# Layer 1 with every product 64 by 64, row halves on different sums, and two of five output products on GpSimd

## What was changed

Every product of layer 1 in the steady rounds is 64 rows by 64 columns. A projection is split into two halves over the 128 input channels; the second half is added to the first in the same PSUM bank two steps later. In each of the five steps of a round (`pair_round`) the lower row half of the array works on one sum and the upper row half on another. The rounds before pair 4 and after the last pair stay as they were. For pairs with `on_pool`, ScalarE copies q with its bias to SBUF (`q_copy`) and GpSimd multiplies it by the ratio; the other o are formed by VectorE as before. `ev` and `o` get two buffers each. The copies and additions of the last product move to one step later for the upper row half, and the places of the two tiles of an odd pair are swapped in them.

```diff
@@ -63,6 +63,7 @@
 LAG = 5
 LAG_1 = 3
 LAST = 2
+OPENING = 4
 HEAD = LAG + 3
 STATS_FROM, STATS_TO = HEAD, TILES - 2
 STAT = 9
@@ -137,7 +138,7 @@
 
         e = sbs("e0 e1", TILE)
         vv = sbs("v0 v1", TILE)
-        ev, o = sbs("ev o", TILE)
+        ev, o, q_copy = sbs("ev0 ev1", TILE), sbs("o0 o1", TILE), sb("q_copy", TILE)
         rec, ratio = sbs("rec0 rec1", TILE), sbs("ratio0 ratio1", TILE)
         ys = sbs("ys0 ys1", TILE)
 
@@ -167,10 +168,10 @@
         relu_ready, k_ready, tanh_ready, ff_ready, x1_ready = sems("relu_ready k_ready tanh_ready ff_ready x1_ready")
 
         qkv_ready, bias_done, bias_ready = sems("qkv_ready bias_done bias_ready")
-        kb_done, vb_done, qb_done, den_done, num_done, ob_done = sems(
-            "kb_done vb_done qb_done den_done num_done ob_done")
-        e_ready, v_ready, ev_ready, rec_ready, ratio_ready, o_ready, ys_ready, y_ready, last_y_ready = sems(
-            "e_ready v_ready ev_ready rec_ready ratio_ready o_ready ys_ready y_ready last_y_ready")
+        k_half, v_half, q_half, kb_done, vb_done, qb_done, den_done, num_done, ob_done = sems(
+            "k_half v_half q_half kb_done vb_done qb_done den_done num_done ob_done")
+        e_ready, v_ready, ev_ready, q_ready, rec_ready, ratio_ready, o_ready, ys_ready, y_ready, last_y_ready = sems(
+            "e_ready v_ready ev_ready q_ready rec_ready ratio_ready o_ready ys_ready y_ready last_y_ready")
 
         GN_DVE = 4
 
@@ -245,6 +246,18 @@
 
         def pair_on(p, lag, pairs):
             return lag <= p < pairs + lag
+
+        def on_pool(p, pairs):
+
+            return p % 5 in (1, 3) and 3 <= p < pairs - 4
+
+        def copies_before(b, p, pairs):
+
+            return b * sum(on_pool(i, PAIRS) for i in range(PAIRS)) + sum(on_pool(i, pairs) for i in range(p))
+
+        def rounds_before(b):
+
+            return b * (PAIRS - OPENING)
 
         def pair_wait(eng, sem_, b, count, each=1):
 
@@ -500,21 +513,106 @@
                         last = one(dst[to, :], exp_b[at, :], x[at, :])
                     return last
 
+                def free_query(p):
+
+                    if on_pool(p - 1, pairs):
+                        pe.wait_ge(q_ready, copies_before(b, p, pairs))
+                    else:
+                        need(o_ready, p)
+
                 def query(p):
 
-                    need(o_ready, p)
+                    free_query(p)
                     project(q_bank, 0, b, p, p % 2 == 1).then_inc(qb_done, 1)
 
+                def row_half(r):
+                    return slice(r * IC, (r + 1) * IC)
+
+                def free_output(p, r):
+                    need(ys_ready, (p - 1) * 2 + r + 1, 2)
+
+                def last_half(p, r, dst):
+
+                    for to in (row_half(0), row_half(1)):
+                        last = one(dst[to, :], wm_t[row_half(r), to], o[p % 2][row_half(r), :])
+                    last.then_inc(ob_done, 1)
+
                 def last_product(p, banks=(bank[0], bank[1])):
 
                     need(o_ready, p + 1)
+                    for r in range(2):
+                        if banks[r] is bank[r]:
+                            free_output(p, r)
+                        last_half(p, r, banks[r])
+
+                def mix_half(dst, x, p, r):
+
+                    return one(dst[row_half((r + p) % 2), :], exp_b[row_half(r), :], x[row_half(r), :])
+
+                def project_half(dst, which, p, r):
+
+                    w = qkv_g[(b + p // PAIRS) % 2][row_half(r), which * IC:(which + 1) * IC]
                     for h in range(2):
-                        if banks[h] is bank[h]:
-                            need(ys_ready, (p - 1) * 2 + h + 1, 2)
-                        half = slice((h + p) % 2 * IC, ((h + p) % 2 + 1) * IC)
-                        for to in (slice(0, IC), slice(IC, C)):
-                            last = one(banks[h][to, :], wm_t[half, to], (ev if p == pairs - 1 else o)[half, :])
-                        last.then_inc(ob_done, 1)
+                        to = row_half((h + p) % 2 if which == 0 else h)
+                        last = mm(dst[to, :], w, tile_at(b * TILES + p * 2 + h)[row_half(r), :], start=r == 0, stop=r == 1)
+                    return last
+
+                def second_mix(p):
+
+                    mix_half(num_bank, ev[p % 2], p - 2, 1).then_inc(num_done, 1)
+                    mix_half(den_bank[(p - 1) % 2], e[(p - 1) % 2], p - 1, 1).then_inc(den_done, 1)
+
+                def second_output(p):
+
+                    free_output(p, 1)
+                    last_half(p, 1, bank[1])
+
+                def pair_round(p):
+
+                    first = p == OPENING
+                    if images > 1 and p == 6:
+                        free_output(p - 4, 0)
+                        group_norm(b + 1, 1, bank[0])
+                    if images > 1 and p == 9:
+                        free_output(p - 4, 0)
+                        pe.wait_ge(gn_dve, (norms_before(b + 1, 1) + 1) * GN_DVE)
+                        biases(bank[0], b + 1)
+                    if p == PAIRS:
+                        pe.wait_ge(qkv_ready, b + 2)
+
+                    need(e_ready, p)
+                    project_half(k_bank, 1, p, 0).then_inc(k_half, 1)
+                    if not first:
+                        second_mix(p - 1)
+
+                    need(v_ready, p)
+                    project_half(v_bank, 2, p, 0).then_inc(v_half, 1)
+                    if not first:
+                        second_output(p - 5)
+
+                    free_query(p - 3)
+                    project_half(q_bank, 0, p - 3, 0).then_inc(q_half, 1)
+                    pe.wait_ge(k_half, rounds_before(b) + p - OPENING + 1)
+                    project_half(k_bank, 1, p, 1).then_inc(kb_done, 1)
+
+                    need(ratio_ready, p - 2)
+                    need(ev_ready, p - 1)
+                    mix_half(num_bank, ev[p % 2], p - 2, 0)
+                    need(e_ready, p)
+                    need(rec_ready, p - 2)
+                    mix_half(den_bank[(p - 1) % 2], e[(p - 1) % 2], p - 1, 0)
+                    pe.wait_ge(v_half, rounds_before(b) + p - OPENING + 1)
+                    project_half(v_bank, 2, p, 1).then_inc(vb_done, 1)
+
+                    if images > 1 and p == 6:
+                        small_free(b + 1, 1)
+                    if images > 1 and p == 9:
+                        pe.wait_ge(bias_ready, b + 2)
+                    need(o_ready, p - 3)
+                    free_output(p - 4, 0)
+                    last_half(p - 4, 0, bank[0])
+                    pe.wait_ge(q_half, rounds_before(b) + p - OPENING + 1)
+                    project_half(q_bank, 0, p - 3, 1).then_inc(qb_done, 1)
 
                 def denominator(p):
 
@@ -526,7 +624,7 @@
 
                     need(ratio_ready, p)
                     need(ev_ready, p + 1)
-                    mix(num_bank, ev, p).then_inc(num_done, 1)
+                    mix(num_bank, ev[p % 2], p).then_inc(num_done, 1)
 
                 if images == 1:
                     wait(pe, relu_ready, g - 3, HJ)
@@ -545,36 +643,24 @@
                         numerator(0)
                         wait(pe, z_lo_ready, g - 2)
                         denominator(1)
-                    elif p <= pairs:
+                    elif p < OPENING or p == pairs:
                         if p == 3:
                             pe.wait_ge(bias_ready, b + 1)
-                        if images > 1 and p == 6:
-                            need(o_ready, p - 3)
-                            group_norm(b + 1, 1, q_bank)
-                        if images > 1 and p == 9:
-                            need(o_ready, p - 3)
-                            pe.wait_ge(gn_dve, (norms_before(b + 1, 1) + 1) * GN_DVE)
-                            biases(q_bank, b + 1)
-                        held = images > 1 and p in (6, 9)
-                        if not held:
-                            query(p - 3)
+                        else:
+                            second_mix(p - 1)
+                            second_output(p - 5)
+                        query(p - 3)
                         numerator(p - 2)
                         denominator(p - 1)
                         if p > 3:
                             last_product(p - 4)
-                        if images > 1 and p == 6:
-                            small_free(b + 1, 1)
-                        if images > 1 and p == 9:
-                            pe.wait_ge(bias_ready, b + 2)
-                        if held:
-                            query(p - 3)
-                    if p < pairs:
-                        if p == PAIRS:
-                            pe.wait_ge(qkv_ready, b + 2)
+                    if p < OPENING:
                         need(e_ready, p - 1 if p == 2 else p)
                         project(k_bank, 1, b, p, False).then_inc(kb_done, 1)
                         need(v_ready, p - 1 if p == 2 else p)
```

(64 more changed lines are left out.)

## The program it belongs to

```python
xg = group_norm(x)                      # 32 groups of 4 channels
q, k, v = Wq @ xg, Wk @ xg, Wv @ xg     # each 64 x 128 channels
ek = exp(k)
num = exp(B) @ (ek * v)                 # exp(B): 64 x 64
den = exp(B) @ ek
x = x + Wm @ (q * (num / den))          # Wm: 128 x 64
```

## Where the time went without the edit

| what | value |
|---|---|
| median of 3 runs | 1600.9 us (1599.85 to 1601.95) |
| profiled execution | 1600.91 us, its span 1597.9 us |
| TensorE busy | 1548.2 us (97%) |
| VectorE busy | 1420.4 us (89%) |
| GpSimd busy | 1363.1 us (85%) |
| ScalarE busy | 1328.5 us (83%) |
| reciprocals of layer 1 (VectorE) | 64, 3350 ns each |

### One profiled run, no edit

The page is one execution under the profiler, slowest core; times in us unless marked ns, Lnnn a source line. Parts: engine busy times, 40 slices in busy tenths (PEclk is TensorE's granted clock), DMA queues, the critical chain, the costliest instruction groups (busy, mean ns, idle before and its releaser), DMA issues.

```text
span 1597.9 us, 29285 instructions
## 1 busy us (share of the span) xinstructions
PE 1548.2 (97%) x7886; PEld 963.7 (60%) x7886; DVE 1420.4 (89%) x4713; ACT 1328.5 (83%) x2840; POOL 1363.1 (85%) x1620
## 2 busy tenths in 40 slices
PE   1799999999999999999999999999999999999998
PEld 1577777777226777777524777777777777762222
DVE  6789999988998999988899999998888888869998
ACT  2799999999558999999856999999999999974554
POOL 0799999999779999999878999999999999975887
PEclk9999999999999999999999999999999999999999
DMA  8300000000262000000045100000000000001223
GB/s 314 137 1 1 1 2 1 1 1 1 85 238 101 1 1 1 1 1 1 1 168 202 54 1 1 1 1 1 1 1 1 1 1 1 1 1 53 106 116 148
DMA packets 13216, 70.15 MB, mean 44 GB/s; under 512 B 1664, under 2 KB 3072, under 8 KB 6144
## 3 DMA queue, kind: packets, MB, share of 16 engines
q1 hardware_dynamic: 12048, 67.61, 11.2%
q10 hardware_dynamic: 1008, 0.70, 0.1%
HBM read 34.74 MB, written 33.55 MB: 43 GB/s over the span
## 4 chain that ended last, share of the span: by engine, by line
PE 93%; DVE 3%; issue 1%; ACT 1%; DMA 1%; POOL 1%; SPq 0%; DVEq 0%; POOLq 0%; ACTq 0%
PE bank L389 28%; PE bank L332 24%; PE bank L336 14%; PE bank L378 9%; PE bank L379 9%; PE bank L380 9%; DVE rec L1125 1%; DVE gn_in L943 1%; DMA xs<-x 1%; DVE halves L990 0%; ACT normed L652 0%; DVE ratio L1131 0%; SPq L264 0%; ACT u L682 0%; DVE o L1115 0%
## 5 line engine op out<-in xcount | busy, mean ns | idle before, releaser
L813 POOL TENSOR_TENSOR kk<-kk 128x512 f32<-128x512 f32 x512 | 533.3, 1042 | 56.8 <-ACT kk L673 56.5
L389 PE MATMUL bank<-kk,value_t 128*128 128x512 f32 x1024 | 522.5, 593 | 0.0
L673 ACT ACTIVATE kk<-bank,bias_kr 128x512 f32<-128x512 f32 x512 | 336.8, 682 | 7.4 <-PE bank L380 5.4
L378 PE MATMUL bank<-z_hi,wkr_hi 128*128 128x512 f32 x640 | 325.0, 508 | 1.2 <-DVE z_lo L1022 0.9
L379 PE MATMUL bank<-z_hi,wkr_lo 128*128 128x512 f32 x640 | 252.5, 394 | 0.0
L380 PE MATMUL bank<-z_lo,wkr_hi 128*128 128x512 f32 x640 | 251.8, 393 | 0.0
L841 POOL TENSOR_TENSOR rstd<-moment,minus_half 128x8 f32<-128x8 f32 x124 | 203.2, 1639 | 21.7 <-DVE moment L1001 21.4
L1125 DVE RECIPROCAL rec<-bank 128x512 f32<-128x512 f32 x64 | 214.4, 3350 | 2.8 <-PE bank L332 2.8
L652 ACT ACTIVATE normed<-t,shift,rstd 128x128 f32<-128x128 f32 x512 | 211.7, 503 | 2.9 <-POOL shift L856 2.8
L1079 DVE SCALAR_TENSOR_TENSOR bank<-th,bank 128x512 f32<-128x512 f32 x128 | 89.1, 696 | 125.5 <-PE bank L389 125.5
L336 PEld LDWEIGHTS bank<-cst,normed 128*128 128x128 f32 x1024 | 127.7, 141 | 90.9 <-issue 68.3
(11 more groups left out here) (102 smaller groups left out, 3073.7 us busy)
## 6 DMA issues: line engine op xcount, KB each, us to landing
out<-xs SPq DMA_DIRECT2D x30, 1024.0 KB, 3.9
xs<-x SPq DMA_DIRECT2D x24, 1024.0 KB, 4.8
xs<-x SPq DMA_DIRECT2D x15, 512.0 KB, 11.8
out<-xs SPq DMA_DIRECT2D x2, 512.0 KB, 2.6
out<-xs SPq DMA_DIRECT2D x4, 256.0 KB, 2.3
xs<-x SPq DMA_DIRECT2D x2, 256.0 KB, 9.1
key_t<-w_key_t ACTq DMA_DIRECT2D x1, 256.0 KB, 8.1
value_t<-w_value_t SPq DMA_DIRECT2D x1, 256.0 KB, 11.1
```

Source lines behind the costliest of these rows:

```text
L378: mm(dst, wkr_hi[:, w], z_hi[:, :], start=True, stop=False)
L389: mm(bank[5][:, :], value_t[:, piece(j)], kk[:, j * TILE:(j + 1) * TILE], start=(j == 0), stop=(j == HJ - 1)).then_inc(v_done, 1)
L673: f(kk[:, j * TILE:(j + 1) * TILE], bank[3 + j % 2][:, :], ACT.Relu, bias=bias_kr[:, j:j + 1]).then_inc(relu_ready, 1)
L813: tt(k, k, k, ALU.mult).then_inc(k_ready, 1)
```

## Timing with the edit

New time over old: 0.9958, so close to no change.

The changed kernel takes 1594.0 us (1593.38 to 1594.71, 5 runs) against 1600.9 us before (1599.85 to 1601.95, 5 runs): the ratio is 0.9958, 95% interval 0.9947 to 0.997, 6.9 us less. The profiled execution took 1594.5 us, its span is 1592.5 us.

A forecast was written before the change was run, and what follows sets the result against it. TensorE and VectorE together were taken to bound layer 1's steady rounds at 4.60 us a pair. VectorE's 12 us, less 1 us for waits and 2 us for the ends, gave 9 us less: 1592 us, range 1585 to 1600.

The forecast's parts named there:

- the price of the turns: TensorE in layer 1's steady rounds: 0.3 us of 4.60 a pair goes at two turns between 128-row and 64-row products; without them 4.30.
- two engines bound it together: Steady part of layer 1: TensorE and VectorE, both busy 40.00 of 40 us, limit a pair; helping one alone gives little.
- the 12 us from VectorE: Layer 1: 18 of 64 output products go to GpSimd, at about 0.66 us each, so VectorE has 12 us less.
- 1 us for engines that wait for each other: Layer 1 rounds: 1 us taken from the 12 us gain for three nearly full engines waiting on one another.
- 2 us for the ends of layer 1: Three ends of layer 1: 2 us lost as output halves run one step later and GpSimd has more additions left.
- the slower side: GpSimd holds back ScalarE's copies and TensorE, its backlog delays layer 0's squares: kernel 1606 us; chance of slower 0.12.
- GpSimd's rounds of 5.1 us: Layer 1 rounds where GpSimd forms an output take it 5.1 us, holding back ScalarE's copies and through them TensorE.

## Review

### Why the prediction was right, and which of its steps failed

The prediction said 1592 us (1585 to 1600); 1594.0 us were measured. The direction and the range held, but two terms of the sum were wrong, one by its reason and one by its size. That the number came so close is partly luck, because the errors went opposite ways: the sum began 3.6 us too low (12 us, where TensorE had 15.6), the waits cost 5.1 us more than the 1 us put down for them, and the rest 0.6 us more than its 2 us.

**The main cause.** The kernel is faster because the 64 by 64 products save TensorE two turns between products of 128 rows and of 64 rows in each steady round, 0.30 us of 4.60. With all 64 of the output products o = (q + bias) * ratio left on VectorE, the rest of the change took 1593.3 us, which is all of the measured gain. TensorE alone held the kernel before at 4.60 us a pair: ten passes at 0.43 us and 0.15 us more at each of the two turns fill the round. The change takes its own need to 4.29 us. Two turns a round added to the kernel before made it 12.3 us slower than a control with a tiny product of 128 rows at the same place and no turns (1618.3 and 1606.0 us), 0.24 us in a steady round. The second buffer of o is no rival: where it was put into the kernel before together with GpSimd's o, the rounds in which TensorE waited for no o still took 4.60 us, with VectorE idle for 0.39 us in them.

The Trainium skill, "TensorEngine Tiling (Array Packing)", section Key Properties, says that changing the tiling mode drains the engine. The trace agrees: at the change of shape the gap between weight loads is 0.96 us, where two passes are 0.86 us.

**Right: the price of the turns.** The prediction put TensorE's need at 4.30 us a pair, with five full steps left and the turns gone. Measured: 4.28 to 4.30 us in each steady round that waits for nobody; issuing 20 products for 14 showed no cost.

**Failed: "two engines bound it together", and the 12 us from VectorE.** The prediction read VectorE's 40.00 busy of 40 us as a second limit at 4.60 us a pair, and took the gain from the 18 o that leave VectorE. But VectorE needs only 4.43 us a pair with all o on it. In the kernel before it ran at 4.43 us while it was catching up, with an o of 652 ns; later it waited about 0.17 us in each round for TensorE to free the buffer of o. That wait was shown as busy time: the o became 751 ns long and lost its 0.08 us of overlap with the reciprocal ahead. With the 64 by 64 rounds and all o on VectorE the rounds took 4.43 us, now paced by VectorE. The right sum starts from TensorE's 15.6 us (52 rounds at 0.30 us), not from 12 us.

**Mis-sized: 1 us for engines that wait for each other.** In the two rounds of five with an o from GpSimd, TensorE waits for it: 4.63 us instead of 4.29, in 18 rounds 6.1 us. GpSimd, in order, first multiplied exp(k) by v, which had to wait until the second half of a numerator had left its buffer free, and formed the o after that. With the o put first in GpSimd's program the steady rounds all took 4.28 to 4.30 us and the kernel 1588.0 us, 6.0 us less than the changed kernel, with GpSimd busier still (39.1 of 40 us against 38.3). So GpSimd's share of the work was not the limit; its order was. As the change stands, its second part only makes good what it costs: five rounds take 22.1 us whether VectorE forms all o (5 x 4.43) or GpSimd forms two of them (3 x 4.29 + 2 x 4.63).

**About right: 2 us for the ends of layer 1.** Of TensorE's 15.6 us, 6.1 go to those waits; 9.5 would be left, and 6.9 were measured, so 2.6 us went elsewhere. The traces put nearly all of it into the third stretch. From its first reciprocal to its last, each stretch is 2.2 us shorter in the changed kernel (68.93 and 66.73 us in the first, 143.06 and 140.82 in the third). Turns and waits come to that in the first two (12 rounds at 0.30 less 4 at 0.34 us), but would give 5.0 us in the third (28 rounds and 10 waits). What is missing there, 2.8 us, is as long as the pipeline's added lag. In the kernel before, the reciprocal of the last pair starts 4.82 us after its exp(k):

```profile
1581.51 0.69 ACT L759 ACTIVATE e<-bank,bias_qkv 128x512 f32<-128x512 f32 x1
```

```profile
1586.33 3.35 DVE L1125 RECIPROCAL rec<-bank 128x512 f32<-128x512 f32 x1
```

In the changed kernel it is 7.65 us:

```profile
1573.24 0.69 ACT L852 ACTIVATE e<-bank,bias_qkv 128x512 f32<-128x512 f32 x1 [0.28 <-PE bank L557]
```

```profile
1580.89 3.35 DVE L1233 RECIPROCAL rec<-bank 128x512 f32<-128x512 f32 x1
```

TensorE's lead of 8.3 us at the last exp(k) is therefore 5.4 us at the last reciprocal, and the spans differ by the same 5.4 us. In the first two stretches the lag is added too (4.0 and 7.4 us at the last pair), but shorter rounds at their beginning and before their end make good for it. These pieces were read from the traces; no run took the lag away alone. The spans differ by less than the medians' 6.9 us because the profiled execution of the changed kernel was 0.9 us late before layer 1 began (first exp(k) at 403.44 us, 402.58 before); its mean granted clock in the first 100 us was 0.95, against 1.00.

**Did not come: the slower side.** GpSimd's rounds of 5.1 us were to delay the squares with which layer 0 starts again. From the last reciprocal of the first stretch to the third of the second it takes 325.5 us (325.6 before), from the last of the second to the first of the third 584.3 us (583.8 before). Where GpSimd's o was put into the kernel before without the 64 by 64 rounds, though, a loss did come: 1617.3 us, with four of five rounds at 5.10 to 5.16 us, TensorE waiting for the o itself, and 1.8 and 2.2 us more in the same two intervals between the stretches (327.4 and 586.0 us).

### What to carry to other kernels

Two engines that are both busy all the time need not both set the pace: look for a stretch where one of them catches up, and compare the length of its instructions and their overlap there with the steady part. Here a VectorE that only waited showed it as an instruction 0.1 us longer and an overlap lost. Before moving work to a less loaded engine in order, place it by when its reader wants it, not behind work whose own inputs come late: the same load was worth nothing in one order and 5.3 us in the other (1593.3 and 1588.0 us). And on TensorE count the turns between shapes of rows in a loop; here each cost 0.12 to 0.15 us.

### What the runs showed of the hardware

- TensorE was "busy" for 40.00 of 40 us at 4.60, 4.43 and 4.29 us a pair alike, waits for VectorE included in the second. The Trainium skill, "Perfetto Trace Analysis", section Identifying the Most-Contended Engine, says that matmul busy time is no good measure of how close a kernel is to its roofline; the three kernels agree. The distance between starts showed the pace.
- A VectorE instruction of 128 x 512 that reads PSUM was recorded with 652 ns where its inputs and its buffer were ready early and with 751 ns where it had to wait, with no idle time ahead of it in either case.
- A 64-row product with a single moving column between 128-row products made the round 0.36 us longer (4.96 against 4.60 us); a 128-row one made it 0.11 to 0.12 us longer (4.71 or 4.72 us).
